# ScalarE's share of the gathered rows enlarged, and layer four's gates split in two

**Profile.** One profiled execution on the slowest core, in us unless ns is written; L12 is line 12 of the kernel. 1 busy time (PEld: TensorE's weight loads), 2 busy tenths in 40 slices (PEclk: granted clock), 3 DMA queues, 4 the chain that ended last, 5 costly groups with the idle time before them and its releaser, 6 DMA issues.

```text
span 3830.1 us, 66912 instructions
## 1 busy us (share of the span) xinstructions
PE 2985.6 (78%) x12911; PEld 2238.1 (58%) x12911; DVE 1367.9 (36%) x3894; ACT 887.4 (23%) x2117; POOL 2876.9 (75%) x3052
## 2 busy tenths in 40 slices
PE   3667676666787777787788888989998878788787
PEld 2455565555565555555566666666666656566565
DVE  7787777767211211111122222222221222222221
ACT  4665555555100000000011111111111111111111
POOL 7777777777777777777777777777777777777775
PEclk7888888888878888888899999999998998999999
DMA  8444334444444444444444444444443444444443
GB/s 205 115 115 116 115 116 115 115 115 116 131 118 118 117 117 117 116 118 118 117 123 130 130 129 130 130 130 130 133 127 115 117 116 116 116 115 117 115 115 93
DMA packets 223352, 465.04 MB, mean 121 GB/s; under 512 B 70907, under 2 KB 119026, under 8 KB 222944
## 3 DMA queue, kind: packets, MB, share of 16 engines
q0 software_dynamic: 145728, 398.13, 36.3%
q10 hardware_dynamic: 50234, 44.73, 3.9%
q1 hardware_dynamic: 26982, 17.85, 1.9%
HBM read 428.44 MB, written 32.00 MB: 120 GB/s over the span
## 4 chain that ended last, share of the span: by engine, by line
POOL 72%; issue 23%; PE 2%; ACTq 1%; DVE 0%; DMA 0%; ACT 0%; POOLq 0%; DVEq 0%
POOL both L714 72%; PE ps L1439 1%; ACTq L856 1%; PE pB L474 1%; ACTq L891 0%; ACTq L851 0%; DMA both<-msg_dram,idx 0%; PE pB L475 0%; DVE ust L1123 0%; PE pB L507 0%; DMA idx_first<-in_src_dram 0%; PE ps L1406 0%; PE pA L467 0%; ACT tT L530 0%; ACT both L561 0%
## 5 line engine op out<-in xcount | busy, mean ns | idle before, releaser
L1439 PE MATMUL ps<-both,onehot 128*125 x7200 | 2017.8, 423 | 455.3 <-DMA both<-h_dram,idx 233.1
L1439 PEld LDWEIGHTS ps<-both,onehot 128*125 128x125 f32 x7200 | 1385.8, 206 | 923.4 <-issue 735.3
L714 POOL DMA_INDIRECT both<-h_dram,idx x1453 | 1373.7, 945 | 443.1 <-issue 442.5
L714 POOL DMA_INDIRECT both<-in_x_dram,idx x757 | 717.1, 947 | 230.8 <-issue 230.8
L714 POOL DMA_INDIRECT both<-msg_dram,idx x731 | 692.8, 948 | 223.0 <-issue 222.7
L1105 DVE SCALAR_TENSOR_TENSOR onehot<-dstf,bound,pI 128x2250 f32<-128x2250 f32 x200 | 511.6, 2558 | 41.8 <-issue 41.8
L530 ACT COPY tT<-pA 128x500 f32<-128x500 f32 (+1 forms) x200 | 104.0, 520 | 1479.0 <-PE pA L467 1199.4
L828 ACT ACTIVATE both<-both,usc 128x256 f32<-128x256 f32 x782 | 401.9, 588 | 28.7 <-DVE usc L1144 28.3
L585 DVE TENSOR_SCALAR aggn<-ps,rdeg 125x256 f32<-125x256 f32 x150 | 72.6, 484 | 808.5 <-PE ps L1439 806.8
L1123 DVE BATCH_NORM_STATS2 ust<-both 128x6 f32<-128x256 f32 x782 | 280.0, 412 | 148.4 <-DMA both<-in_x_dram,idx 98.9
L467 PE MATMUL pA<-ident,aggn 125*128 125x125 f32 x400 | 93.7, 323 | 273.6 <-DVE aggn L585 272.8
(11 more groups left out here) (172 smaller groups left out, 2103.4 us busy)
## 6 DMA issues: line engine op xcount, KB each, us to landing
both<-h_dram SPq DMA_DIRECT2D x4352, 1.0 KB
both<-h_dram ACTq DMA_DIRECT2D x2432, 1.0 KB
both<-in_x_dram SPq DMA_DIRECT2D x2176, 1.0 KB
both<-msg_dram SPq DMA_DIRECT2D x2176, 1.0 KB
both<-h_dram,idx POOLq DMA_INDIRECT x1453, 3.1
both<-in_x_dram,idx POOLq DMA_INDIRECT x757, 3.0
both<-msg_dram,idx POOLq DMA_INDIRECT x731, 3.7
h_dram<-Hs ACTq DMA_DIRECT2D x100, 112.0 KB
```

The lines of the kernel that those rows point to most:

```text
L714: g.indirect_dma_start(ring[:, at:at + D], None, table, bass.IndirectOffsetOnAxis(idx[:, c:c + 1], 0))\
L1439: i = pe.matmul(ps[q][0:TN, 0:n], onehot[:, q, j, :], both[:, bass.ds(offs[j], n)], start=(j == 0 and (L == 0 or t >= HEADS)), stop=(j == ...
```

**Starting point.**

| what | value |
|---|---|
| median of 3 runs | 3837.12 us (3834.16 to 3837.29) |
| the profiled execution's own time, and its span | 3832.05 us, 3830.1 us |
| GpSimd (POOL) busy over the span | 2876.9 us, 75% |
| TensorE (PE) busy over the span | 2985.6 us, 78% |
| TensorE busy from 1900 to 2900 us (mostly layer three) | 890.43 of 1000 us, granted clock 0.98 |
| TensorE busy from 2900 to 3760 us (layer four) | 681.83 of 860 us, granted clock 0.93 |
| chain that ended last | POOL 72%, issue 23% |
| all idle time before L714 put down to anything but issue | 6.3 us |

**Task.**

```python
h = relu(layernorm(x)); h0 = h.at[0].set(mask_embed)
for i in range(3):                                     # layers one to three
    agg = segment_sum(h0[src], dst) / max(deg, 1)
    z = batchnorm(agg @ Wl[i] + b[i] + h0 @ Wr[i])
    h0 = (relu(z) if i != 2 else z) + h0
x = x + h0
f = relu(layernorm(x))
msg = relu(relu(f @ Wrel[r].T + brel[r]) @ Wrel[r].T + brel[r])   # both relations r, per node
agg = segment_sum(msg[src, rel], dst)                  # layer four
i, f, g, o = split(agg @ Wih.T + bih + bhh)
c = sigmoid(i) * tanh(g);  hn = sigmoid(o) * tanh(c)
out = x + (relu(relu(hn @ W1.T + b1) @ W2.T + b2) @ W3.T + b3)
```

**Patch.** ScalarE's rows a tile go from 32, 24 and 16 in layers two, three and four to 36, 28 and 24, each tuple giving the rows at its places in the tile. By the formula of `own_chunks` ScalarE then fetches 12, 9 and 8 whole chunks in place of 11, 8 and 5, and GpSimd five chunks fewer. Indices are loaded up to 16 at a time in place of 8. In layer four the first 12 rows come right behind the copy of the turned tile, 4 behind `act_w2`, 8 behind the store. The gates' first four activations wait on a semaphore of their own (`s_zin`) that TensorE gives with the fourth gate product. In `pe_w3` the bias product comes first, ahead of the wait. For the last tile alone, seven products of 256 columns whose results nothing reads are put ahead of `mlp1` (six) and `pe_w2` (one).

```diff
-OWN_BLOCKS = {1: (1, 3), 2: (2, 1), 3: (1, 1)}
+OWN_ROWS = {1: (10, 26), 2: (12, 8, 8), 3: (12, 4, 8)}
-BLOCK = 8
+LOAD = 16
...
-    every = ceil(P / BLOCK / sum(OWN_BLOCKS[L]) * PER_TILE)
+    every = ceil(P / sum(OWN_ROWS[L]) * PER_TILE)
...
+                if c == 3:
+                    i.then_inc(s_zin, 1)
             i.then_inc(s_z, 1)
...
         def pe_w3(pe, t):
+            pe.matmul(pE[0:TN, 0:D], ones[0:1, 0:TN], b3r[0:1, :], start=True, stop=False)
             pe.wait_ge(s_w2c, t + 1)
-            pe.matmul(pE[0:TN, 0:D], z12[:, 1, :], w3[:, :], start=True, stop=False)
-            pe.matmul(pE[0:TN, 0:D], ones[0:1, 0:TN], b3r[0:1, :], start=False, stop=True).then_inc(s_w3, 1)
+            pe.matmul(pE[0:TN, 0:D], z12[:, 1, :], w3[:, :], start=False, stop=True).then_inc(s_w3, 1)
...
         def act_gates(a, k, t):
-            a.wait_ge(s_z, k + 1)
+            a.wait_ge(s_zin, t + 1)
...
+                if c == 4:
+                    a.wait_ge(s_z, k + 1)
                 i = a.activation(gate[:, c, :], p, f, bias=bihc[:, 0, g:g + 1])
...
-            def own_rows(L, t, u0, u1):
+            def own_rows(L, t, place):
...
-                for u in range(u0, u1):
-                    at = (t * sum(OWN_BLOCKS[L]) + u) * BLOCK
+                at = t * sum(OWN_ROWS[L]) + sum(OWN_ROWS[L][:place])
+                end = min(at + OWN_ROWS[L][place], P * len(OWN_CHUNKS[L]))
+                if t == 0 and place == 0:
+                    all_stored(a, L)
+                while at < end:
                     m, p0 = at // P, at % P
+                    n = min(end - at, P - p0, LOAD)
+                    at += n
...
                             act_w2(a, t)
+                            own_rows(L, t, 1)
                             a.wait_ge(s_new, k + 1)
                             store_rows(a, out, ot[:, q, :], t, stored(t))
-                            rows_behind(L, t)
+                            own_rows(L, t, 2)
...
                     for j, stage in stages(L, TILES - 1).items():
+                        if L == LAYERS:
+                            for _ in range({9: 6, 11: 1}.get(j, 0)):
+                                pe.matmul(pA[:, 256:512], ident[:, :], wih[:, 0, 0:D], start=True, stop=True)
                         stage()
```

More of the change, by code:

```diff
@@ L46 @@
 NRC = len(ROW_CHUNKS)
-OWN_BLOCKS = {1: (1, 3), 2: (2, 1), 3: (1, 1)}
+OWN_ROWS = {1: (10, 26), 2: (12, 8, 8), 3: (12, 4, 8)}
 OWN_SLOTS = {1: 4, 2: 2, 3: 2}
 OWN_SEMS = 4
-BLOCK = 8
+LOAD = 16
 def own_last(L, m):
-    return ((m + 1) * P // BLOCK - 1) // sum(OWN_BLOCKS[L])
+    return ((m + 1) * P - 1) // sum(OWN_ROWS[L])
 def own_begin(L, m):
-    return m * P // BLOCK // sum(OWN_BLOCKS[L])
+    return m * P // sum(OWN_ROWS[L])
 def own_chunks(L):
-    every = ceil(P / BLOCK / sum(OWN_BLOCKS[L]) * PER_TILE)
+    every = ceil(P / sum(OWN_ROWS[L]) * PER_TILE)
     for c0 in range(every, CHUNKS):
@@ L164, in last_reader @@
     return max(t for t in range(TILES) if s_low(t) <= c)
-OWN_EVERY = {i: own_chunks(i)[0] for i in OWN_BLOCKS}
-OWN_CHUNKS = {i: own_chunks(i)[1] for i in OWN_BLOCKS}
+OWN_EVERY = {i: own_chunks(i)[0] for i in OWN_ROWS}
+OWN_CHUNKS = {i: own_chunks(i)[1] for i in OWN_ROWS}
 def by_rows(L):
@@ L388, in gnn @@
         s_z = sem("s_z")
+        s_zin = sem("s_zin")
         s_add = sem("s_add")
@@ L838, in units @@
                     unit_rows(u)
-            def own_rows(L, t, u0, u1):
+            def own_rows(L, t, place):
+                if L not in OWN_CHUNKS:
+                    return
                 nodes, table = (N, (x, H[1], H[2])[L]) if L < LAYERS else (2 * N, MSG)
                 flat = table.rearrange("(a n) d -> a (n d)", a=1).bitcast(U8)
-                for u in range(u0, u1):
-                    at = (t * sum(OWN_BLOCKS[L]) + u) * BLOCK
+                at = t * sum(OWN_ROWS[L]) + sum(OWN_ROWS[L][:place])
[3 more added lines that the diff above has]
+                while at < end:
                     m, p0 = at // P, at % P
-                    if m >= len(OWN_CHUNKS[L]):
-                        return
+                    n = min(end - at, P - p0, LOAD)
+                    at += n
                     at0 = own_at[L][m % OWN_SLOTS[L]]
@@ L851, in own_rows @@
                     _, rows = nc.values_load_multi_w_load_instructions(
-                        sidx_own[L][m:m + 1, L // LAYERS, p0:p0 + BLOCK], engines=(mybir.EngineType.Activation,),
+                        sidx_own[L][m:m + 1, L // LAYERS, p0:p0 + n], engines=(mybir.EngineType.Activation,),
                         min_val=0, max_val=(nodes - 1) * 4 * D,
                         skip_runtime_bounds_check_because="the indices of the edges' sources")
-                    for e in range(BLOCK):
+                    for e in range(n):
                         a.dma_start(scr[p0 + e:p0 + e + 1, at0:at0 + D].bitcast(U8),
                                     flat[:, bass.ds(rows[e], 4 * D)]).then_inc(s_own[m % OWN_SEMS], 16)
[L859 to L870, removed]
             general = flag_of(a)
@@ L896, in _ @@
                         act_turned(a, L, k, q)
-                        rows_in_wait(L, t)
+                        own_rows(L, t, 0)
                         if L == 0 and t + 1 < STEPS:
@@ L914, in _ @@
                             act_turned_h(a, t)
-                            rows_between(L, t)
+                            own_rows(L, t, 1)
                             ready(a, s_y2, t)
                             act_y1(a, t)
-                            rows_behind(L, t)
+                            own_rows(L, t, 2)
                             if t + 2 < TILES:
```

**Effect.** Run time went up by 2.4%.

| | before | after |
|---|---|---|
| median | 3836.41 us (3834.16 to 3838.68, 6 runs) | 3927.78 us (3925.46 to 3935.39, 6 runs) |
| ratio, 95% interval | 1 | 1.0241 (1.0228 to 1.0254) |
| the profiled execution's own time, and its span | 3832.05 us, 3830.1 us | 3926.47 us, 3923.4 us |

The account below looks back on a forecast made before the run. The prediction took GpSimd's train of gathers, 1.25 us a chunk, to bound layers two to four. Fewer gathers (6.3 us) plus the end (2.0 us) took 8.3 us off 3837.1, giving 3829 us, range 3825 to 3835.

Parts of the forecast that it names:

- Five gathers fewer, 6.3 us: GpSimd's train, layers two to four: one, one and three chunks fewer at 1.25 us each, 6.3 us off the path.
- ScalarE's added work counts nothing: Layers two to four: added rows cost ScalarE 0.35 us each, 1.4 or 2.8 us a tile, counted as no loss.
- TensorE has room, so it may stand: Layer four: TensorE, idle a fifth of it, may stand about 1.4 us a tile; the train doesn't wait for it.
- The end gains 2 us: Last tile's bare chain: earlier gates, bias product out and idle products together counted as 2 us gained.
- the gates' early start: Last tile: four first gates start about a microsecond earlier, ahead of the last two gate products, worth some 0.8 us.
- the bias product out of the chain: Last tile: the bias product of 1.21 us leaves the chain.
- a kept clock: Last tile: seven idle products may delay the first small product up to 1 us, regained if the clock stays up.
- The rival: Layer three: ScalarE's four extra rows make TensorE fall behind, 0.4 us a tile, about 3849 us; chance of slower 0.08.
- The sum: Whole kernel: 6.3 us from gathers plus 2.0 us at the end, 8.3 us off 3837.1 us.

**Why the prediction was wrong.**

The main cause: the new places of ScalarE's rows in layer two made most of its register loads of row indices start at a column 2 past a multiple of four, and such loads of 10 or 16 indices take two to three times as long (3.77 us against 1.30 us for 16, 2.48 against 1.20 for 10). They stand on ScalarE's serial loop of a tile, which had little room. The loop, 18.5 us a tile before, where GpSimd's gathers need 18.9 us, went to 22.0 us, and the layer grew by 101.4 us. This was shown from both sides: with the same 36 rows at the same places and only the loads cut at multiples of four, the kernel took 3824.9 us, against 3927.78 us for the change as made; with the 32 rows of the kernel before and loads that start 2 past a multiple of four, it took 3950.13 us.

Point by point:

- **Five gathers fewer, 6.3 us.** The step said that GpSimd's train of gathers, one behind the other, sets the time at 1.25 us a chunk, so five chunks fewer are worth 6.3 us. As a price this held wherever the train still set the pace: layer three came out 1.5 us shorter for one chunk. In layer two the premise fell: GpSimd waited 104.4 us for TensorE to free slots, where it had waited 0.9 us.
- **ScalarE's added work counts nothing.** This step failed, in layer two. It priced a row at 0.35 us of issue, worked the delay out for layer four alone, and left the register loads out. For layer four it was right: the gates start 5.29 us behind the copy of the turned tile in place of 3.82 us (medians), 1.5 us later where 1.4 us was forecast, and the stretch from the layer's first gather to the end still came out 6.5 us shorter. Between two copies of layer two ScalarE has to issue its first rows, wait for the dense product and its addition, store, load and issue the remaining rows. Before, rows ended and the next copy began at 1511.66 and 1514.41 us in one tile and at 1531.14 and 1532.00 us in the next: under 3 us to spare; in 8 of 43 tiles it was late already. The change put two more rows behind the store (some 0.65 us) and swapped three loads of about 0.83 us for loads of 3.77 and 2.48 us there, 3.8 us more, 4.4 us in all. That overruns the room, and ScalarE was late to the copy in each of the 37 tiles from 1100 to 1900 us.
- **TensorE has room, so it may stand.** It had room for work, not for a wait in its queue. The products of the aggregation stand behind the dense product in its program; while it waits for ScalarE's copy (8 us in each of 37 tiles) it multiplies nothing, in one tile from 1509.45 to 1518.61 us, no ring slot comes free, and GpSimd came to wait 104.4 us for slots. The clock was lower too. In that tile, the stretch of the dense product runs at a granted clock of 0.50 after the wait of 9.16 us (columns: length, then busy us and instructions of PE, PEld, DVE, ACT and POOL, the granted clock, DMA share and GB/s):

```profile
1518.50:1523.60 5.10, 4.99 (x11) 3.16 (x12) 0.06 (x1) 0.00 (x0) 3.88 (x5) 0.50 0.40 114
```

and before, with hardly a wait, at 1.00:

```profile
1515.70:1518.50 2.80, 2.80 (x13) 1.94 (x12) 0.07 (x1) 0.00 (x0) 2.03 (x3) 1.00 0.38 119
```

  That is 1.2 GHz in place of 2.4 GHz, and it lengthens the dense product, which ScalarE's loop waits for, by some 2.4 us in this tile. It isn't the main cause: with the loads cut at multiples of four the dense product still took 2.04 + 1.91 + 1.21 us in a tile, at the same granted clock of 0.50, and the kernel was fast.
- **The end gains 2 us.** The step expected the gates' early start, the bias product out of the chain and a kept clock to give 2 us. The last tile, after:

```profile
3910.33 0.40 PE L468 MATMUL pA<-ident,aggn 125*128 125x125 f32 x2 [0.61 <-DVE aggn L592]
...
3913.45 1.13 ACT L566 ACTIVATE both<-pB,bihc 128x125 f32<-128x125 f32 x4 [2.26 <-PE pB L508]
3913.98 2.46 PEld L1456 LDWEIGHTS pA<-wih,ident 128*128 128x128 f32 x12
...
3918.89 0.70 PE L527 MATMUL pE<-w,both 128*125 128x256 f32 x2
3919.70 0.42 DVE L625 TENSOR_TENSOR both<-pE,Hs 125x256 f32<-125x256 f32 x1 [3.19 <-PE pE L527]
```

and before:

```profile
3813.08 0.41 PE L467 MATMUL pA<-ident,aggn 125*128 125x125 f32 x2 [0.61 <-DVE aggn L587]
...
3825.34 0.42 DVE L620 TENSOR_TENSOR both<-pE,Hs 125x256 f32<-125x256 f32 x1 [5.18 <-PE pE L524]
```

  From the turn of the tile to the last addition it is 9.37 us, where it had been 12.26 us. The direction was right and the size too small: 2.9 us. The gates start 3.12 us behind the turn in place of 4.02 us, as forecast; the bias product, 1.21 us, has left the chain; the last product takes 0.70 us in place of 1.19 us, at a granted clock of 1.00 over the chain in place of 0.83. That the seven idle products did the last is argued: no run leaves them out.
- **The rival.** The prediction named the right kind of failure, dense steps held up by ScalarE until TensorE falls behind the train, but put it in layer three, where TensorE is busiest, at 3849 us. It came in layer two, where ScalarE has most rows a tile. Layer three with its 28 rows lost nothing; all its places start at multiples of four.
- **The sum.** With the loads cut at multiples of four, the kernel took 3824.9 us, 8.0 us less than the kernel before (3832.92 us), close to the forecast 8.3 us. That it comes so close is partly luck: in the profiled executions layers two to four and the end gain 9.0 us, and what stands ahead of layer two loses 1.0 us. So the terms that were counted were sound, and the one that was set to zero cost about 100 us.

The Trainium skill, in "SBUF — State Buffer", section "Specifications (TRN2)", gives SBUF lines of 16 bytes, which four of these indices fill, and a penalty for each cross to a new line. The traces agree in direction: 16 indices from 2 past a multiple of four touch five groups of four in place of four and take 3.77 us in place of 1.30 us, while loads of two that end with their group stay short (0.78 us). Why it is as much as 2.5 us, no run here shows. Its "Runtime: NRT & Kernel Launch", section "Instruction fetch mechanics", puts register loads, which that page describes as coming from HBM, at about 200 ns a register. These loads read SBUF, and the measurement decides: (3.77 - 1.63) / 10 = 0.21 us an index from 6 to 16 where the load starts 2 past a multiple of four, and about 0.07 us from 4 to 16 (0.49 to 1.30 us) where it starts at one.

**What to carry to other kernels.**

Before giving an "idle" engine more work, add up its serial loop in every stage that gets some of it, with register loads and issues, which busy time leaves out. Look in the timeline at how long that engine really waits for its neighbour: where the wait is shorter than the added work, as in layer two here (under 3 us against 4.4 us), the engine will be late and the neighbour will wait for it. When the sizes of work blocks change, look at where each block's index loads begin: on this chip it paid to keep them at multiples of four 32-bit words, or to take the odd ones in a short load first. And idle time of an engine is no room for a wait in the middle of its program: TensorE was busy 78% of the span before and still fell behind when one product waited 8 us a tile.

**What the runs showed of the hardware.**

- ScalarE's load of indices from SBUF into registers takes (medians) 0.49 us for 4, 0.72 to 0.85 us for 8 and 1.30 us for 16 when it starts at a multiple of four words, and 1.63, 2.48, 3.38 and 3.77 us for 6, 10, 14 and 16 when it starts two words past one. A load of 2 from there, which ends at the next multiple, takes 0.78 us (43 loads). Starts one or three words past a multiple were not tried.
- Cutting one such load into more loads can pay: 0.91 + 1.31 + 0.83 us for 2, 16 and 8 indices, against 3.76 + 2.37 us for 16 and 10.
- A row of 1 KB with a register address costs ScalarE about 0.33 us of issue (the median from one row's issue to the next), and none of it shows as busy time: ScalarE's busy time was 887.4 us before and 886.3 us after, while it became the engine that held up layer two.
